# Audio tower with routed experts: first load in two pieces, eight banks for the weight turns, and the border between the two phases reordered

## The diff under test

The first batch is loaded as 112 rows and 13 rows in two transfers. The weight turns go round eight PSUM banks. The weights wqkv and the parts of vT share one tile, `mixed`, with the first expert's up weights; these are split in the step before the last of the tower: high parts on ScalarE, one low part on GpSimd and one on VectorE. In the last step VectorE makes the choice of experts, the entries and the slots first, then the gate product of the shared expert, with the first half of the table work between its pieces; TensorE's ranking product goes ahead of the shared expert's last products. The first entries are fetched ahead of the last store, and ScalarE scales the first gathered rows at the end of the tower block. The loops of both phases keep their instructions.

```diff
+        mixed = sbuf("mixed", [P, 2 * KC * 2 * HID], F32R)
+        assert 2 * KC * QKV + 2 * KC * P == 2 * KC * 2 * HID
+        first_up = [mixed[:, q * KC * 2 * HID:(q + 1) * KC * 2 * HID].rearrange("p (k h) -> p k h", k=KC) for q in range(2)]
...
+        scaled = Signal(sem("t_scaled"))
+        w_hi, w_lo = ([Signal(sem(f"{part}{n}")) for n in range(3)] for part in ("w_hi", "w_lo"))
...
-        wqkv = resident("wqkv", [P, KC, QKV])
+        wqkv = [mixed[:, q * KC * QKV:(q + 1) * KC * QKV].rearrange("p (k h) -> p k h", k=KC) for q in range(2)]
+        TAIL_OF_WQKV = 2 * KC * QKV
+        vT = [mixed[:, TAIL_OF_WQKV + q * KC * P:TAIL_OF_WQKV + q * KC * P + KC * C].rearrange("p (k c) -> p k c", k=KC)
+              for q in range(2)]
...
-        vT = [sbuf(f"vT_{part}", [P, KC, C], F32R, tower) for part in ("high", "low")]
...
+            EVEN = C // 16 * 16
...
-                    sp.dma_start(X[0][0:C, :, :],
-                                 x[0].rearrange("(a c) d -> c a d", a=3)).then_inc(x_in.of((0, 0)), 16)
+                    first = x[0].rearrange("(a c) d -> c a d", a=3)
+                    sp.dma_start(X[0][0:EVEN, :, :], first[0:EVEN, :, :]).then_inc(x_in.of((0, 0)), 16)
+                    sp.dma_start(X[0][EVEN:C, :, :], first[EVEN:C, :, :]).then_inc(rest_in, 16)
...
-                                                ps[:, n % 2, :].rearrange("p (k m) -> p k m", k=KC),
+                                                ps[:, n % 8, :].rearrange("p (k m) -> p k m", k=KC),
...
-                        if n >= 2:
-                            pe.wait_ge(s_lo, n - 1)
+                        if n >= 8:
+                            pe.wait_ge(s_lo, n - 7)
                         for k in range(KC):
-                            last = nc.tensor.transpose(ps[:, n % 2, k * P:(k + 1) * P], src[:, k * P:(k + 1) * P],
+                            last = nc.tensor.transpose(ps[:, n % 8, k * P:(k + 1) * P], src[:, k * P:(k + 1) * P],
...
+                    act.wait_ge(rest_in, 16)
...
+                    if n == NB + LAG - 1:
+                        for b in ((0, NB - 2), (0, NB - 1)):
+                            sp.wait_ge(y_out.of(b), y_out.at(b))
+                            sp.wait_ge(scattered.of(b), scattered.at(b))
+                        sp.dma_start(entries[0][:], routed[0:GROUP, :].rearrange(
+                            "(p i) c -> p i c", p=P)).then_inc(entries_in.of((0, 0)), 16)
                     if has(3):
                         sp.wait_ge(h3_sb.sem, h3_sb.at(g))
                         alone(sp)
                         sp.dma_start(rows_of(out, g), h3[g[1] % 2][0:C, :]).then_inc(h3_out.of(g), 16)
                 each_step(sp, step)
-                for b in ((0, NB - 2), (0, NB - 1)):
-                    sp.wait_ge(y_out.of(b), y_out.at(b))
-                    sp.wait_ge(scattered.of(b), scattered.at(b))
-                sp.dma_start(entries[0][:], routed[0:GROUP, :].rearrange(
-                    "(p i) c -> p i c", p=P)).then_inc(entries_in.of((0, 0)), 16)
...
+                    def rank():
+
+                        pe.wait_ge(m16_sb.sem, m16_sb.at(g))
+                        pe.wait_ge(aT_lo.sem, aT_lo.at(f))
+                        nc.tensor.matmul(ps[0:C, 3, RANKS:RANKS + E], tri[0:C, 0:C], m16[0:C, :],
+                                         start=True, stop=True)
+                        nc.tensor.matmul(ps[:, 3, RANKS + E:RANKS + 2 * E], ones16[0:C, :], m16[0:C, :],
+                                         start=True, stop=True).then_inc(rank_ps.sem, 1)
+
...
+                    if end:
+                        rank()
...
-                        pe.wait_ge(m16_sb.sem, m16_sb.at(g))
-                        pe.wait_ge(aT_lo.sem, aT_lo.at(f))
-                        nc.tensor.matmul(ps[0:C, 3, RANKS:RANKS + E], tri[0:C, 0:C], m16[0:C, :],
-                                         start=True, stop=True)
-                        nc.tensor.matmul(ps[:, 3, RANKS + E:RANKS + 2 * E], ones16[0:C, :], m16[0:C, :],
-                                         start=True, stop=True).then_inc(rank_ps.sem, 1)
+                        if not end:
+                            rank()
...
+                        if n == NB + LAG - 2:
+                            act.wait_ge(kv_ps.sem, kv_ps.at((0, NB - 1)))
+                            for u in range(2):
+                                act.wait_ge(w_in[u].of((0, 0)), w_in[u].at((0, 0)))
+                                nc.scalar.activation(first_up[0][:, :, u * HID:(u + 1) * HID], raws[u],
+                                                     ACT.Copy).then_inc(w_hi[u].sem, 1)
...
+                for i in range(T):
+                    act.wait_ge(rows_in[i], 16)
+                    nc.scalar.activation(rows[i][:], rows[i][:], ACT.Copy,
+                                         scale=entries[0][:, i, 1:2]).then_inc(scaled.sem, 1)
...
+                def count_tiles():
+
+                    then(nc.vector.tensor_tensor(tiles_f[:], base[0:1, :], first_row[:], ALU.subtract))
+                    then(nc.vector.tensor_scalar(tiles_f[:], tiles_f[:], float(P - 1), None, ALU.add))
+                    whole_part(whole_i[:], tiles_f[:], tiles_f[:], None, P.bit_length() - 1)
+                    whole_part(whole_i[:], triples, tiles_f[:], ONE_THIRD, THIRD)
+
...
+                def count_groups():
...
+                    def gated():
...
+                    def scored():
...
+                    def picked():
...
+                    def inner():
...
+                    def summed():
...
+                    def entered():
...
+                    def ranked():
...
+                        if n == NB + LAG - 2:
+                            dve.wait_ge(w_hi[1].sem, 1)
+                            nc.vector.tensor_tensor(first_up[1][:, :, HID:2 * HID], raws[1],
+                                                    first_up[0][:, :, HID:2 * HID].bitcast(F32),
+                                                    ALU.subtract).then_inc(w_lo[1].sem, 1)
...
+                    if end:
+                        dve.wait_ge(ex_sb.sem, ex_sb.at(g))
+                        scored()
+                        picked()
+                        entered()
+                        ranked()
+                        gated()
+                        count_tiles()
+                        inner()
+                        count_groups()
+                        summed()
...
+                        if n == NB + LAG - 2:
+                            pool.wait_ge(w_hi[0].sem, 1)
+                            alone(pool)
+                            nc.gpsimd.tensor_tensor(out=first_up[1][:, :, 0:HID], in0=raws[0],
+                                                    in1=first_up[0][:, :, 0:HID].bitcast(F32),
+                                                    op=ALU.subtract).then_inc(w_lo[0].sem, 1)
...
-            W13 = [[sbuf(f"up_{part}{p}", [P, KC, 2 * HID], F32R, c2) for part in ("hi", "lo")] for p in range(2)]
+            W13 = [first_up, [sbuf(f"up_{part}", [P, KC, 2 * HID], F32R, c2) for part in ("hi", "lo")]]
...
-                            split_up(group, 0)
-                            split_up(group, 1)
-                            for i in range(size(group)):
-                                scale_rows(group, i)
...
-                            split_up(group, 0)
-                            split_up(group, 1)
```

More of the change, by code:

```diff
@@ L192, in audio_tower @@
         with ExitStack() as c0:
-            q_in, kv_in, o_in, w1_in, w3_in, w2_in, small_in = (
+            EVEN = C // 16 * 16
+            q_in, kv_in, o_in, w1_in, w3_in, w2_in, small_in, rest_in = (
                 c0.enter_context(nc.semaphore(n)) for n in
-                ("q_in", "kv_in", "o_in", "w1_in", "w3_in", "w2_in", "small_in"))
+                ("q_in", "kv_in", "o_in", "w1_in", "w3_in", "w2_in", "small_in", "rest_in"))
             s_const, s_const2, s_pe, s_hi, s_lo, s_set, s_empty = (
@@ L543, in attend @@
                         last.then_inc(pv_ps.sem, 1)
+                    def rank():
[5 more added lines that the diff above has]
+                                         start=True, stop=True).then_inc(rank_ps.sem, 1)
+                    end = n == NB + LAG - 1
                     if has(0):
@@ L798, in lo_part, with then, whole_part @@
                         "p (k c) -> p k c", k=KC), dst[0][:, :, 0:C].bitcast(F32), ALU.subtract)
+                done = [0]
+                def then(ins):
+                    ins.then_inc(tables, 1)
+                    done[0] += 1
+                    dve.wait_ge(tables, done[0])
+                def whole_part(dst_i, dst, src, factor, shift):
+                    if factor is not None:
+                        then(nc.vector.tensor_scalar(dst, src, factor, None, ALU.mult))
+                        src = dst
+                    then(nc.vector.tensor_copy(dst_i, src))
```

(142 more changed lines are left out.)

## The program it belongs to

```python
h = tok(x)                                   # x: 128 x 375 x 512; softmax((q*s) @ (k*s)) @ v, 125 channels each
h = h + attn(layernorm(h), Wq, Wk, Wv, Wo)   # 8 heads, 2 key/value heads, rope, tanh cap 50
y = layernorm(h)                             # 16000 tokens x 512
scores = softmax(y @ gate_w)                 # 8 experts
_, sel = top_k(scores + expert_bias, 2)
routed_in = y[token_idx] * top_scores_sorted[:, None]     # entries sorted by expert
r = silu(ragged_dot(routed_in, w1, counts)) * ragged_dot(routed_in, w3, counts)
out = silu(y @ sw1) * (y @ sw3) @ sw2        # shared expert, hidden size 448
out = out.at[token_idx].add(ragged_dot(r, w2, counts))
h = h + out
```

## Where the time went without the edit

| what | value |
|---|---|
| time, median of 3 runs | 5725.9 us (5722.24 to 5725.99) |
| time of the profiled execution, its span | 5725.1 us, 5723.4 us |
| TensorE busy, mean granted clock | 5622.9 us (98%), 0.994 |
| VectorE, ScalarE, GpSimd busy | 72%, 59%, 34% |
| first product of the tower block | starts at 42.56 us |
| last instruction on VectorE before the expert block | 3609.53 us, 0.20 us long |
| first expert product | starts at 3619.78 us |

### Its profile

How to read it: one execution, slowest core, us unless ns; L and a number is a source line. 1 busy time by engine, 2 the same in 40 slices (tenths; PEclk the granted TensorE clock), 3 DMA queues, 4 the chain that set the end, 5 groups by cost and what they waited for, 6 DMA issues and landing times. The chain is left out here.

```text
span 5723.4 us, 108990 instructions
## 1 busy us (share of the span) xinstructions
PE 5622.9 (98%) x32139; PEld 4959.8 (87%) x32139; DVE 4128.3 (72%) x9581; ACT 3356.1 (59%) x6244; POOL 1970.1 (34%) x1696
## 2 busy tenths in 40 slices
PE   6999999999999999999999999899999999999998
PEld 5888888888888888888888888799999999999998
DVE  4777777777777777777777776677777777767777
ACT  5666666666666666666666665455555555555555
POOL 1333333333333333333333332233333333333333
PEclk9999999999999999999999999899999999999999
DMA  3111111111111111111111111577777777777756
GB/s 80 50 46 45 47 50 47 45 45 48 50 45 45 47 49 48 45 45 49 49 46 45 47 50 52 151 188 191 190 189 191 188 189 190 191 190 188 183 140 181
DMA packets 362811, 565.57 MB, mean 99 GB/s; under 512 B 91013, under 2 KB 186373, under 8 KB 362757
## 3 DMA queue, kind: packets, MB, share of 16 engines
q1 hardware_dynamic: 295204, 433.22, 25.3%
q0 software_dynamic: 67552, 131.68, 11.4%
HBM read 436.04 MB, written 136.32 MB: 100 GB/s over the span
## 5 line engine op out<-in xcount | busy, mean ns | idle before, releaser
L1557 POOL DMA_INDIRECT out_dram<-res,goal x265 | 464.9, 1754 | 1112.4 <-DMA entries<-routed_entries 465.4
L1091 POOL TENSOR_TENSOR vT_low<-vT_full,vT_high 128x500 fp32r<-128x500 f32 x128 | 162.3, 1268 | 1603.7 <-ACT vT_high L768 1603.7
L701 ACT ACTIVATE weights_raw<-ps,negmax 128x512 f32<-128x512 f32 x512 | 349.9, 686 | 420.1 <-PE ps L516 410.6
L1273 PE MATMUL ps<-rT_hi,up_hi 128*128 128x384 f32 (+1 forms) x2548 | 534.0, 332 | 1.6 <-DVE rT_lo L1457 1.6
L1273 PE MATMUL ps<-rT_hi,up_lo 128*128 128x384 f32 (+1 forms) x2548 | 533.3, 331 | 0.0
L1273 PE MATMUL ps<-rT_lo,up_hi 128*128 128x384 f32 (+1 forms) x2548 | 533.2, 331 | 0.0
L1367 ACT ACTIVATE uT_hi<-egb 128x384 fp32r<-128x384 f32 (+1 forms) x364 | 187.9, 516 | 533.7 <-DVE egb L1477 526.1
L1114 POOL DMA_INDIRECT routed_entries<-entry,slot x256 | 320.2, 1251 | 468.2 <-DVE slot L983 425.7
L1273 PEld LDWEIGHTS ps<-rT_hi,up_hi 128*128 128x128 f32 x2548 | 444.3, 188 | 10.2 <-issue 2.0
L1273 PEld LDWEIGHTS ps<-rT_hi,up_lo 128*128 128x128 f32 x2548 | 442.2, 188 | 0.0
L1273 PEld LDWEIGHTS ps<-rT_lo,up_hi 128*128 128x128 f32 x2548 | 441.9, 188 | 0.0
(11 more groups left out here) (244 smaller groups left out, 14928.4 us busy)
## 6 DMA issues: line engine op xcount, KB each, us to landing
early<-in_x SPq DMA_DIRECT2D x128, 750.0 KB
early<-in_L_ffn_w SPq DMA_DIRECT2D x91, 896.0 KB, 6.0
early<-in_L_ffn_w SPq DMA_DIRECT2D x91, 768.0 KB, 6.2
weights_raw<-in_L_ffn_w SPq DMA_DIRECT2D x91, 768.0 KB, 5.1
normed_rows<-y SPq DMA_DIRECT2D x128, 250.0 KB
out_dram<-h SPq DMA_DIRECT2D x128, 250.0 KB
weights_raw<-in_L_ffn_w SPq DMA_DIRECT2D x182, 128.0 KB, 5.3
early<-in_L_ffn_w SPq DMA_DIRECT2D x91, 128.0 KB, 2.3
```

Source lines behind the costliest of these rows:

```text
L701: nc.scalar.activation(e[:, i, :], ps[:, (i + 1) % 2, :], ACT.Exp, bias=negmax[:, i:i + 1], accum_out=total[:, i:i + 1]).then_inc(e_sb.sem, 1)
L1273: ins = nc.tensor.matmul(ps[:, bank, 0:n], w[a][:, k, col:col + P], rT[b][:, k, 0:n], start=(k == 0 and i == 0), stop=(k == KC - 1 and i = ...
L1557: nc.gpsimd.indirect_dma_start(out, bass.IndirectOffsetOnAxis(ap=goal[group[1] % 2][:, i:i + 1], axis=0), res[i][:], None, bounds_check=la ...
```

## On the chip

The edit hardly moved the run time (-0.32%).

The changed kernel takes 5704.7 us (median of 8 runs, 5703.64 to 5708.96) against 5722.08 us of the kernel before beside it (8 runs, 5720.8 to 5725.99): ratio 0.9968, 95% interval 0.9958 to 0.9978, so 17.4 us less. The prediction said 5714, which is 12 us less than the 5725.9 that it started from, with 5720 as the upper and 5709 as the lower end: the direction was right, the size was not.

A forecast was written before the change was run, and what follows sets the result against it. The change was taken to act only where TensorE stands still: the opening, bound by loads (about 6.5 us saved), and the border, with VectorE as the chain (about 5.5). The sum, 12 us, gave 5714 us, range 5709 to 5720.

The forecast's parts named there:

- the opening: Start of the kernel, bound by loads: product of 42.56 us starts at 35 to 37, about 6.5 us saved.
- the uneven load: Opening: load of 125 rows seems spread over few of 16 DMA engines, query weights queued behind; split, estimated at 7 us.
- the first turn: Opening: first weight turn, at 20.50 us before, comes at about 13 with the load split into 112 and 13 rows.
- the landing of the last weights: Opening: the last weights to land, at some 30 us, then bind, so the product starts at 35 to 37.
- The banks: Opening, weight turns: eight banks take about 2.5 us of waits for VectorE out of ten turns.
- The border: Tower's last step to expert block: tables end 2.5 to 3 us sooner, 5.65 us behind them becomes about 2.9; about 5.5 saved.
- the cost of the splits in the drain: Border: a low part moved into the step before costs some 0.4 us.
- its way to the other side: Last weights bind anyway, opening gives 2.5 us; GpSimd's low part delays the scatters, border gives 3: 5720, no difference of note.
- from the end of the tables to the turns of the rows: Border: 5.65 us before; with splits and scaling done, the block's entry and its clearing remain, about 2.9 us.
- The loop: Both loops keep their instructions; the change acts only at opening and border, and gains there come off the end one for one.

## Looking back

### Why the prediction was wrong

**The main cause of the 17.4 us is the opening, and within it the first load.** With the load of x in one piece again the kernel took 5716.18 us, 11.5 more than the changed one, and its first product started 9.95 us later; with two banks again it took 5711.55, and the first product started 4.66 us later; with both put back 5719.13, 14.4 us more. These runs were made at another time than the changed kernel's, beside a kernel before that took 5724.1 us in place of 5722.08, so the three times are good to about 2 us; the starts agree among themselves to 0.2. The load of 125 rows is what held the query weights back: the share of busy transfer engines while it was alone tells it. The first 8 us in 40 slices of 0.2 us, busy share in tenths and GB/s, of the kernel before and of the changed one:

```profile
DMA  0000000008200242234579999999999999999999
GB/s 1 0 0 0 0 0 0 0 0 51 10 20 20 82 102 92 102 102 143 174 256 328 358 317 256 215 174 174 215 174 205 184 205 184 164 184 184 184 174 164
```
```profile
DMA  0000000009922369999999999999999999999999
GB/s 1 0 0 0 0 0 0 0 0 205 143 10 31 102 225 369 379 440 379 348 317 256 287 256 266 256 205 184 215 246 246 215 195 246 195 184 195 266 205 266
```

From 3.0 to 3.6 us the transfers of before move some 100 GB/s at two to three tenths of the engines, those of the changed kernel 369 to 440 at nine tenths. In the Trainium skill, "DMA: Bandwidth & Descriptors", section "Why a DMA increments its semaphore by 16 and not by 1", a transfer is put on the largest number of engines up to 16 that divides the outer dimension on both its sides, which makes 5 for 125 rows and 16 for 112. The shares above and the first reader's start, 14.47 us against 7.70, agree with it. So do the times at which the transfers reported their ends. In the kernel before, the semaphore of x rose five times from 13.99 to 14.45 us. That of the query weights, 32 reports in all, had 22 by 11.61 us; the other ten came from 16.56 to 20.37, five for each half. In the changed kernel all 32 came from 7.64 to 11.16 us. So eleven sixteenths of the query weights had landed by 11.6 us, and the rest came only after x had ended.

**The step that failed first: the size of the opening, 6.5 us forecast and 14.0 measured.** The prediction saw the uneven load and put the first turn at 13 us; it came at 11.29. The term that it had wrong is the landing of the last weights: it let them land at some 30 us, for which it gave no row, and so put the first product at 35 to 37. They do bind, ScalarE waits 1.22 us for them, but they were there by 23.2 us, and the first product followed 5.4 us later. With one load again and eight banks kept they came at 33.15. So the load held back not the query weights alone, but everything queued behind it, by 10 us. The rate of the transfers went with it: from 10 to 20 us they moved 196 GB/s before, 374 in the changed kernel, 214 in the changed kernel with one load, and 377 in it with two banks. The four stretches in this order (the last column is GB/s):

```profile
10.00:20.00 10.00, 0.00 (x0) 0.00 (x0) 0.00 (x0) 2.11 (x2) 2.34 (x1) 1.00 1.07 196
```
```profile
10.00:20.00 10.00, 6.60 (x40) 6.39 (x40) 6.39 (x10) 6.64 (x11) 2.28 (x1) 1.00 1.06 374
```
```profile
10.00:20.00 10.00, 0.00 (x0) 0.00 (x0) 0.00 (x0) 2.11 (x2) 2.22 (x1) 1.00 1.06 214
```
```profile
10.00:20.00 10.00, 6.86 (x29) 5.37 (x30) 4.15 (x6) 3.58 (x6) 2.31 (x1) 1.00 1.06 377
```

The busy share is full in all four, so "all engines busy" did not mean "all the bytes that there can be". Why the same share carries half the bytes with the uneven load was not isolated.

**The banks were priced at 2.5 us and gave 4.6.** The 2.5 was the sum of TensorE's waits for VectorE, four of 0.65 us. It left out that the turns themselves got shorter. From the first turn to the first product it took 22.06 us with two banks (33.25 less 11.19) and 17.30 with eight (28.59 less 11.29). With two banks the pairs of turns began 2.59 us apart, from the first to the last. With eight, a turn came every 0.85 us at first, with ScalarE waiting 0.26 us for it, and the last four turns took together what two had taken; first before, then the changed kernel:

```profile
28.27 1.94 PE L305 MATMUL ps<-ident,raw_o 128*128 128x128 f32 x8 [0.65 <-DVE wqkv_lo L284]
```
```profile
15.98 1.91 PE L315 MATMUL ps<-ident,raw_o 128*128 128x128 f32 x16
```

Why they ran at twice the pace, at a granted clock of 1.00 in both kernels, was not isolated. The wait of 1.22 us for the last weights took a part of this gain back.

**The border: 5.5 us forecast, 0.6 to 1.5 us seen.** The gains came, and the cost was missed. From the store of batch 125's y to the first expert product the changed kernel took 82.63 us. The kernel before took 86.25, or 83.2 without the 3.03 us of its half-clock step; the kernel before with only the shared tile took 84.11. From the store of the last batch's y on the border gave nearly what was forecast: 35.63 us, where those two took 39.85 and 40.73, so 4.2 to 5.1 less. But the step ahead of it took 22.53 us in place of 18.90.

The prediction put the cost of the splits in the drain at 0.4 us, for VectorE's low part, and in its sum took GpSimd's for free; its way to the other side had that operation delay the scatters. What it held was y: GpSimd's 3.94 us operation, started 0.06 us ahead of VectorE's y, made y last 4.17 us in place of 0.55, and y is on the chain. Moved past y, it made VectorE's own low part last 5.37 us in place of 2.02, and the kernel took 5702.8 us. With both low parts on VectorE the step took 18.91 us again, the whole stretch 78.63 and the kernel 5701.35: that is 4.6 to 5.5 us for the border, and 4.0 of them were what the operation on GpSimd had eaten. That this comes near the forecast is partly luck, as its terms were off both ways: from the end of the tables to the turns of the rows it took 1.74 us where 2.9 were forecast.

The Trainium skill, "SBUF — State Buffer", section "Who interferes with whom", says that VectorE and GpSimd share a pair of ports, that for VectorE's copies and scalar operations in their two-port modes the one that comes second waits for the whole instruction of the first, and that a VectorE operation with two inputs in SBUF contends with one of GpSimd that reads SBUF. y is a scalar operation, the low part has two inputs in SBUF, and both durations agree: y ended 0.29 us after GpSimd's operation, the low part 1.90 us after it.

**The loop was forecast to stay and got 2.4 us shorter.** From batch 0 to batch 125 it took 3424.47 us before and 3422.0 to 3422.1 in the seven other kernels, of which one had nothing changed but the shared tile. So it is the place of the tiles; which access gains by it was not isolated.

**The half clock.** Each trace shows a few microseconds at 0.50 in the drain. In the kernel before the first such stretch began 11.7 us after the store of batch 125, in the step of batch 126, and TensorE was busy through all of it; that step took 27.50 us, 3.03 more than the 24.4 to 24.5 of the seven others, in which the stretch began 44 to 45 us after that store. Whether this follows from the tiles' place or only from when it fell in that one execution stays open. That an idle TensorE behind the long y causes it is refuted: with y at 0.55 us it was there as well.

### What to carry to other kernels

Where the first load of a kernel lands later than its bytes explain, look at the busy share of the transfer engines while it is alone: 112 and 13 rows in place of 125 gave 10 us here, because everything queued behind them landed sooner, and the rate before was no guide to the rate after. An operation given to an idle GpSimd is not free while VectorE has its chain there: look at what VectorE runs in those microseconds, and price the longer of the two. And when a change moves tiles, hold its parts against a kernel with the tiles moved and nothing else.

### What the runs showed of the hardware that was not expected

A TENSOR_SCALAR of VectorE that takes 0.55 us took 4.17 beside a 3.94 us operation of GpSimd, and a TENSOR_TENSOR of 2.02 us took 5.37 beside one of 4.01. The same full busy share of the transfer engines (1.07 and 1.06 in the rows) carried 196 GB/s in one kernel and 374 in another over the same 10 us. A load of 125 rows at the head of the queue held five sixteenths of the next 1 MB back from 11.6 to 20.4 us. And the place of a few tiles changed 125 batches by 2.4 us, 0.02 us each, with the same instructions.
